# Shifted window attention: attended values computed token-major beside their row sums, instead of normalised probabilities and head-major values

**Profiler page.** How to read it: one execution, slowest core, us unless ns; L and a number is a source line. 1 busy time by engine, 2 the same in 40 slices (tenths; PEclk the granted TensorE clock), 3 DMA queues, 4 the chain that set the end, 5 groups by cost and what they waited for, 6 DMA issues and landing times.

```text
span 1167.3 us, 44316 instructions
## 1 busy us (share of the span) xinstructions
PE 1097.0 (94%) x16806; PEld 752.4 (64%) x16806; DVE 868.4 (74%) x3148; ACT 743.9 (64%) x2429; POOL 623.5 (53%) x939
## 2 busy tenths in 40 slices
PE   6988989999999979999999999999999999999997
PEld 3446855555555557777777776777777764567765
DVE  5974678999999978989989985555555556776764
ACT  0126869999999945665665655555555556655453
POOL 6012458888888844666666664333333332355545
PEclk9998989999999999999999999999999999899999
DMA  7000000000000000000000000000000000000000
GB/s 249 1 1 1 2 2 2 0 0 0 0 0 0 1 2 4 1 0 0 0 0 0 0 2 2 2 2 2 3 2 2 1 2 1 1 12 20 9 18 19
DMA packets 10864, 10.67 MB, mean 9 GB/s; under 512 B 9232, under 2 KB 9872, under 8 KB 10640
## 3 DMA queue, kind: packets, MB, share of 16 engines
q1 hardware_dynamic: 10768, 9.35, 2.7%
HBM read 7.25 MB, written 2.10 MB: 8 GB/s over the span
## 4 chain that ended last, share of the span: by engine, by line
PE 56%; ACT 21%; DVE 12%; issue 7%; POOL 2%; DMA 0%; SPq 0%; ACTq 0%; DVEq 0%; POOLq 0%
ACT big L789 15%; PE bank L1535 9%; PE bank L1898 6%; PE bank L1919 5%; PE bank L1530 5%; DVE big L1351 3%; PE bank L1518 3%; PE bank L159 3%; PE bank L1199 2%; PE bank L1660 2%; PE bank L1240 2%; PE bank L1220 2%; DVE big L1387 2%; PE bank L1230 2%; PE bank L1191 2%
## 5 line engine op out<-in xcount | busy, mean ns | idle before, releaser
L789 ACT ACTIVATE big<-big 128x128 f32<-128x128 f32 x512 | 212.5, 561 | 2.7 <-DVE big L842 2.5
L789 ACT ACTIVATION_READ_ACCUMULATOR big<-big 128x1 f32 x512 | 168.3, 360 | 0.0
L620 POOL TENSOR_TENSOR big<-big 128x512 f32<-128x512 f32 x128 | 132.8, 1040 | 44.4 <-DVE big L831 43.3
L1628 POOL TENSOR_TENSOR big<-g_a,g_b 64x64 f32<-64x64 f32 x128 | 45.4, 355 | 159.2 <-DVE g_a L1618 159.2
L842 DVE CUSTOM_DVE_ANT_0 big<-bank,cst 128x128 f32<-128x128 f32 x512 | 117.9, 286 | 2.9 <-issue 2.9
L1071 POOL TENSOR_TENSOR big<-big 128x512 f32<-128x512 f32 x64 | 66.7, 1042 | 92.3 <-DVE big L1367 92.3
L1609 DVE TENSOR_TENSOR_SCAN g_t<-g_zero_r,bank 128x128 f32<-128x128 f32 x128 | 53.9, 421 | 83.1 <-ACT g_zero_r L1582 83.1
L1582 ACT ACTIVATE g_zero_r<-bank,g_bias 128x64 f32<-128x64 f32 x128 | 40.8, 318 | 88.4 <-PE bank L1535 88.4
L738 PEld LDWEIGHTS bank<-cst,big 128*128 128x128 f32 x512 | 55.7, 141 | 63.7 <-POOL big L620 24.8
L1824 POOL TENSOR_TENSOR big<-big 128x512 f32<-128x512 f32 x48 | 60.9, 1269 | 59.8 <-DVE big L2042 57.3
L738 PE MATMUL bank<-cst,big 128*128 128x128 f32 x512 | 82.4, 283 | 6.2 <-POOL big L620 3.6
(11 more groups left out here) (272 smaller groups left out, 3082.4 us busy)
## 6 DMA issues: line engine op xcount, KB each, us to landing
cst<-consts_dram SPq DMA_DIRECT2D x1, 3364.5 KB, 14.0
out_dram<-h SPq DMA_DIRECT2D x8, 256.0 KB, 2.6
big<-x_dram SPq DMA_DIRECT2D x3, 512.0 KB, 5.7
cst<-consts_dram SPq DMA_DIRECT2D x3, 256.0 KB
big<-x_dram SPq DMA_DIRECT2D x1, 513.0 KB, 4.1
big<-consts_dram SPq DMA_DIRECT2D x4, 96.0 KB, 2.2
cst<-consts_dram SPq DMA_DIRECT2D x4, 48.0 KB, 1.9
g_ih_exchanged<-consts_dram SPq DMA_DIRECT2D x2, 96.0 KB, 7.4
```

The costliest lines, as they stand in the source:

```text
L620: nc.gpsimd.tensor_tensor(P, P, a_rs[t % 4].unsqueeze(2).to_broadcast([128, 4, 128]), ALU.mult).then_inc(a_n_r, 1)
L789: m = nc.scalar.activation(P, P, ACT.Exp, bias=a_mx[tb % 4][:, k:k + 1], scale=-1.0, accum_out=a_sm[tb % 4][:, k:k + 1])
```

**Starting point.**

| what | value |
|---|---|
| time, median of 3 | 1169.22 us (1167.97 to 1169.92) |
| the profiled execution's own time, and its span | 1169.1 us, 1167.3 us |
| exponentials of the window attention, first to last | 162.1 to 409.8 us |
| one turn of the loop taken as a stretch, 361.50 to 376.90 us | 15.40 us |
| busy in it: ACT, PE, DVE, POOL | 15.40, 15.04, 14.33, 12.88 us |
| granted TensorE clock in it | 1.00 |
| in it: L842 on DVE x33, mean | 287 ns |
| in it: L620 on POOL x8, mean | 1040 ns |
| L686, scores of a pair, from 362.64 us, 8 records | 1.14 us |
| L716, projection of a pair, from 364.48 us to the next product at 365.09 us, 16 records | 0.61 us |
| L691, the unread product, from 368.10 us to the next weight load at 369.09 us | 0.99 us |

**Reference program.**

```python
xw = xp.reshape(Bb * nW, WINDOW, C)
qkv = xw @ qkv_weight.T + qkv_bias
qkv = qkv.reshape(Bb * nW, WINDOW, 3, HEADS, hd).transpose(2, 0, 3, 1, 4)
q, k, v = (qkv[0], qkv[1], qkv[2])
attn = jnp.einsum('whqd,whkd->whqk', q * scale, k)
...
attn = attn + jnp.transpose(rpb, (2, 0, 1))[None]
...
attn = jax.nn.softmax(attn, axis=-1)
out = jnp.einsum('whqk,whkd->wqhd', attn, v).reshape(Bb * nW, WINDOW, C)
out = out @ proj_weight.T + proj_bias
```

**Change tried.**

- The values get 16 columns a head instead of 32: 8 channels and, in column 8, a one. The probabilities' transpose becomes the stationary operand, in halves of 64 tokens, and the values with their ones the moving one, so a product has 9 columns and gives tokens by (channels and row sum).
- The row sums of ACT's exponentials, DVE's inversions of them for each four heads, and POOL's multiplications of the probabilities go. DVE inverts 16 sums of a pair at once and multiplies the pair's output by them as it takes it out of PSUM.
- The output of a pair is transposed by TensorE (slot 3), copied by ACT (slot 0), and projected by one product instead of eight.
- The keys are taken out of PSUM by ACT (slot 1) instead of DVE. ACT now copies the transposes of even groups of heads, DVE those of odd ones.
- Transposes and products follow the exponentials one slot earlier. `unread` goes. Eight small DMAs of setup go.

The core of the diff (semaphore names, setup and the waits at the ends of the stage are left out):

```diff
-                nc.vector.memset(a_v[0], 0.0).then_inc(a_setup, 1)
+                nc.vector.memset(a_v[0], 1.0).then_inc(a_setup, 1)
...
-    a_v, a_kz = lane(512, 512), lane(1024, 512)
-    a_oT = lane(1536, 512)
+    a_v, a_kz = lane(512, 256), lane(1024, 512)
+    a_oT, a_o, a_rs = lane(1536, 128), lane(1664, 128), lane(1792, 16)
...
+    a_out = bank(6)[:, 0:144].rearrange("p (h d) -> p h d", d=9)
...
-        def normed(i, t):
-            pool.wait_ge(a_rs_r, i * 8 + (t + 1))
-            P = a_P[t % 4].rearrange("p (j k) -> p j k", j=4)
-            nc.gpsimd.tensor_tensor(P, P, a_rs[t % 4].unsqueeze(2).to_broadcast([128, 4, 128]), ALU.mult).then_inc(a_n_r, 1)
...
-        def unread(i, l):
-
-            pe.wait_ge(a_mx_r, i * 8 + (4 * l + 1))
-            nc.tensor.matmul(scores_bank(0), eye, c("a_bias", 0, 512), start=True, stop=True)
-
         def attended(i, t):
             l, u = t // 4, t % 4
             if u % 2:
+                pe.wait_ge(a_ptd_r, i * 4 + (t // 2 + 1))
+            else:
                 pe.wait_ge(a_pta_r, i * 4 + (t // 2 + 1))
-            else:
-                pe.wait_ge(a_ptd_r, i * 4 + (t // 2 + 1))
             if u == 0:
                 pe.wait_ge(a_v_r, i * 2 + (l + 1))
-
-                pe.wait_ge(a_oT_r, i * 2 + (l + 2))
+                if l or exists(i, -1):
+                    pe.wait_ge(a_o_r, i * 2 + l)
             for j in range(4):
-                m = nc.tensor.matmul(bank(6)[32 * j:32 * j + 32, 128 * u:128 * u + 128], a_v[l][:, 128 * u + 32 * j:128 * u + 32 * j + 32],
-                                     a_PT[t % 4][:, 128 * j:128 * j + 128], start=True, stop=True)
+                for half in (0, 64):
+                    m = nc.tensor.matmul(a_out[half:half + 64, 4 * u + j, :], a_PT[t % 4][:, 128 * j + half:128 * j + half + 64],
+                                         a_v[l][:, 16 * (4 * u + j):16 * (4 * u + j) + 9], start=True, stop=True)
             m.then_inc(a_av_r, 1)
 
+        def outT(i, l):
+            n = i * 2 + l
+
+            pe.wait_ge(a_o_r, n + 1)
+            if exists(i, l, N2 - 2):
+                pe.wait_ge(a_k_r, n + 3)
+            else:
+                pe.wait_ge(a_k_r, NP)
+            nc.tensor.transpose(bank(3)[:, 256:384], a_o[l], eye).then_inc(a_ot_r, 1)
+
         def project(i, l):
 
             pe.wait_ge(a_oT_r, i * 2 + (l + 1))
 
             pe.wait_ge(a_h_r, i * 2 + (l + 1))
-            for s in range(2):
-                for g in range(2):
-                    for half in (0, 64):
-                        m = nc.tensor.matmul(bank(3)[half:half + 64, 128 + 64 * s:192 + 64 * s],
-                                             a_oT[l][:, 128 * (2 * s + g) + half:128 * (2 * s + g) + half + 64], a_pp[:, 64 * g:64 * g + 64],
-                                             start=(g == 0), stop=(g == 1))
-            m.then_inc(a_pr_r, 1)
+            nc.tensor.matmul(bank(3)[:, 128:256], a_oT[l], c("a_p"), start=True, stop=True).then_inc(a_pr_r, 1)
...
-            if u == 3 and exists(i, 0):
-                unread(i, l)
-            ib, tb = back(i, t, 3)
+            ib, tb = back(i, t, 2)
             if exists(ib, 0):
-                pe.wait_ge(a_n_r, ib * 8 + (tb + 1))
+                pe.wait_ge(a_e_r, ib * 8 + (tb + 1))
                 if tb % 2:
-                    pe.wait_ge(a_ptd_r, ib * 4 + (tb // 2 + 1))
+                    pe.wait_ge(a_pta_r, ib * 4 + (tb // 2 + 1))
                 elif tb or exists(ib, -1):
-                    pe.wait_ge(a_pta_r, ib * 4 + tb // 2)
+                    pe.wait_ge(a_ptd_r, ib * 4 + tb // 2)
                 for k in range(4):
                     m = nc.tensor.transpose(bank(4)[:, 128 * k:128 * (k + 1)], a_P[tb % 4][:, 128 * k:128 * (k + 1)], eye)
                 m.then_inc(a_pt_r, 1)
-            ib, tb = back(i, t, 4)
+            if u == 3:
+                ij, lj = (i, 0) if l else (i - 1, 1)
+                if exists(ij, 0):
+                    outT(ij, lj)
+            ib, tb = back(i, t, 3)
             if u and exists(ib, 0):
...
+        def keys(i, l):
+            act.wait_ge(a_qkv_r, i * 2 + (l + 1))
+            nc.scalar.activation(a_k[l], bank(3)[:, 0:128], ACT.Identity, bias=c("a_bk")).then_inc(a_k_r, 1)
...
-            nc.scalar.copy(a_v[l].rearrange("p (h d) -> p h d", d=32)[:, :, 0:8],
+            nc.scalar.copy(a_v[l].rearrange("p (h d) -> p h d", d=16)[:, :, 0:8],
...
-                    m = nc.scalar.activation(P, P, ACT.Exp, bias=a_mx[tb % 4][:, k:k + 1], scale=-1.0, accum_out=a_sm[tb % 4][:, k:k + 1])
+                    m = nc.scalar.activation(P, P, ACT.Exp, bias=a_mx[tb % 4][:, k:k + 1], scale=-1.0)
                 m.then_inc(a_e_r, 1)
-            ib, tb = back(i, t, 3)
-            if tb % 2 and exists(ib, 0):
+            if u == 0 and exists(i, -1):
+                act.wait_ge(a_ot_r, i * 2 + (l - 1))
+                nc.scalar.copy(a_oT[l], bank(3)[:, 256:384]).then_inc(a_oT_r, 1)
+            ib, tb = back(i, t, 2)
+            if tb % 2 == 0 and exists(ib, 0):
                 act.wait_ge(a_pt_r, ib * 8 + (tb + 1))
+                if tb >= 4 or exists(ib, -1):
+                    act.wait_ge(a_av_r, ib * 8 + (tb - 3))
                 nc.scalar.copy(a_PT[tb % 4], bank(4)).then_inc(a_pta_r, 1)
+            if u == 1 and exists(i, l, N2 - 1):
+                keys(i + l, 1 - l)
...
-        def keys(i, l):
-            v.wait_ge(a_qkv_r, i * 2 + (l + 1))
-            nc.vector.tensor_scalar(a_k[l], bank(3)[:, 0:128], c("a_bk"), None, ALU.add).then_inc(a_k_r, 1)
+        def normed(i, l):
+            n = i * 2 + l
+            v.wait_ge(a_av_r, i * 8 + (4 * l + 4))
+            nc.vector.reciprocal(a_rs[l], a_out[:, :, 8]).then_inc(a_rs_r, 1)
+            v.wait_ge(a_rs_r, n + 1)
+            nc.vector.tensor_tensor(a_o[l].rearrange("p (h d) -> p h d", d=8), a_out[:, :, 0:8], a_rs[l].unsqueeze(2).to_broadcast([128, 16, 8]),
+                                    ALU.mult).then_inc(a_o_r, 1)
 
         def slot(i, t):
             l, u = t // 4, t % 4
-            ib, tb = back(i, t, 2)
-            if exists(ib, 0):
-                v.wait_ge(a_e_r, ib * 8 + (tb + 1))
-                nc.vector.reciprocal(a_rs[tb % 4], a_sm[tb % 4]).then_inc(a_rs_r, 1)
...
-            ib, tb = back(i, t, 3)
-            if tb % 2 == 0 and exists(ib, 0):
+            ib, tb = back(i, t, 2)
+            if tb % 2 and exists(ib, 0):
                 v.wait_ge(a_pt_r, ib * 8 + (tb + 1))
                 if tb >= 4 or exists(ib, -1):
                     v.wait_ge(a_av_r, ib * 8 + (tb - 3))
                 nc.vector.tensor_copy(a_PT[tb % 4], bank(4)).then_inc(a_ptd_r, 1)
-            if u == 3:
+            if u == 2:
                 ij, lj = (i, 0) if l else (i - 1, 1)
                 if exists(ij, 0):
-                    v.wait_ge(a_av_r, ij * 8 + (4 * lj + 4))
-                    if exists(ij, -1):
-                        v.wait_ge(a_pr_r, ij * 2 + (lj - 1))
-                    nc.vector.tensor_copy(a_oT[lj], bank(6)).then_inc(a_oT_r, 1)
+                    normed(ij, lj)
```

More of the change, by code:

```diff
@@ L484, in stage1b_dve @@
                 setup3_last_dve(v, 1)
-                stage2_dve(v, start=0)
             g = group(s, 7)
@@ L505, in stage1b_dve @@
             if s == ND + 2:
-                nc.vector.memset(a_v[1], 0.0).then_inc(a_setup, 1)
+                nc.vector.memset(a_v[1], 1.0).then_inc(a_setup, 1)
             if 0 <= s < ND:
@@ L546, in build @@
     xs, xT, a_q, a_k = lane(0, 128), lane(128, 128), lane(256, 128), lane(384, 128)
-    a_v, a_kz = lane(512, 512), lane(1024, 512)
-    a_oT = lane(1536, 512)
+    a_v, a_kz = lane(512, 256), lane(1024, 512)
+    a_oT, a_o, a_rs = lane(1536, 128), lane(1664, 128), lane(1792, 16)
     def four(at, cols):
         return [big[k // 2][:, at + cols * (k % 2):at + cols * (k % 2 + 1)] for k in range(4)]
[L553 to L559, removed]
+    a_P, a_PT, a_mx = four(3072, 512), four(4096, 512), four(5120, 4)
+    a_bqs, a_pb, a_m4 = sb("a_bqs", [128, 1]), sb("a_pb", [128, 128]), sb("a_mask4", [128, 4])
+    a_out = bank(6)[:, 0:144].rearrange("p (h d) -> p h d", d=9)
+    (a_xs_r, a_t_r, a_xT_r, a_qkv_r, a_q_r, a_v_r, a_k_r, a_kz_r, a_sc_r, a_mx_r, a_e_r, a_rs_r, a_o_r, a_pt_r, a_ptd_r, a_pta_r,
+     a_av_r, a_ot_r, a_oT_r, a_pr_r, a_h_r) = (sem("2_" + n) for n in (
+         "rows", "rowsT", "rowsT_copied", "qkv", "q_ready", "v_ready", "k_ready", "k_spread", "scores", "max", "exp", "rsum", "heads_out",
+         "pT", "pT_copied_by_vector", "pT_copied_by_scalar", "attended", "heads_outT", "heads_outT_copied", "projected", "h_written"))
+    m_loaded, LOADED7 = sem("more_consts_loaded"), 17 * 16
     a_setup, a_pb_ps, a_pb_r = sem("2_constants"), sem("2_pb_product"), sem("2_pb")
@@ L627, in slot @@
             l, u = t // 4, t % 4
-            ib, tb = back(i, t, 2)
-            if exists(ib, 0):
-                normed(ib, tb)
             if u == 2 and exists(i, l, N2 - 1):
@@ L769, in rows @@
```

(15 more changed lines are left out.)

**After the run.** Run time went up by 5.5%.

| what | before | after |
|---|---|---|
| time, median of 4 runs | 1169.57 us (1167.97 to 1169.97) | 1235.65 us (1223.54 to 1239.8) |
| ratio, 95% interval | 1 | 1.0548 (1.0521 to 1.0575) |
| profiled execution: own time, span | 1169.1, 1167.3 us | 1237.87, 1236.0 us |
| granted TensorE clock, mean over the span | 0.985 | 0.924 |
| one turn of the attention's loop, from one of ACT's squares (L284) to the next | 15.35 us, mean of 13 | 16.47 us at a clock of 1.00, up to 23.84 us |

The kernel became 5.5% slower, more than the range of the prediction allowed. The granted clock is the share of TensorE's full clock (2.4 GHz) that the profile records: 1.00 is full, 0.50 is the lower level of 1.2 GHz, and a value between them is a stretch with both.

A forecast was written before the change was run, and what follows sets the result against it. The prediction took a cycle of waits through ACT's keys as the bound: 8.0 us a pair, 16.0 a turn against 15.4. Sixteen turns add 10 us, a shorter pipeline gives back 2 us: 1177 us, range 1156 to 1192 us.

The forecast's parts named there:

- The direction: Whole kernel: chance 0.56 of slower by over 0.2%, 0.09 within 0.2%, 0.35 faster by over 0.2%.
- the wait that it rested on: ACT takes the keys before the next exponentials and must wait for the product that makes them.
- ACT was the limit before, and stopped being it: Attention turn: ACT busy 15.40 of 15.40 us before, needing some 11.7 us after; work alone would allow 14 us.
- A cycle through the keys sets the turn: Attention loop: waits from PE's products through ACT's keys, exponentials and copy take 8.0 us a pair, 16.0 a turn.
- the exponentials: ACT, in the cycle: four exponentials without sums take 0.96 us, at an estimated 0.24 us each.
- the new products: PE, in the cycle: products with twice the loads take 0.47 us a slot against 0.37 before, entering the sum twice.
- ACT's copy: ACT, in the cycle after the four exponentials: the PSUM copy takes 0.84 us.
- one group of four transposes: PE, in the cycle: transposes ahead of the products take 0.59 us.
- that side: Faster outcome: with quicker exponentials and products, or ACT ahead of the keys, a turn takes 14.4 us, the kernel 1153 us.
- The clock: PE: less work may lower its clock, which was 1.00, and that would cost more; no size given.

**Why the prediction failed.**

The prediction was 1177 us, with a range of 1156 to 1192 us; the time was 1235.65 us. The direction was right, and so was the wait that it rested on. The size was wrong, because the clock was left out of the sum: with the clock held by putting the unread product back, the changed kernel took 1184.59 us, inside the range.

**ACT was the limit before, and stopped being it: right.** It was busy all of a turn's 15.4 us, and is busy 13.65 of 16.47 us after, at full clock. The estimate had been 11.7 us, with exponentials without sums at 0.24 us from start to start; four of them took 1.16 us from their start to the copy behind them, 0.29 us each. Dropping the sums took 0.09 us off each, not 0.14.

**A cycle through the keys sets the turn: right, and shown.** ACT, not DVE, now takes the keys ahead of four exponentials and of the copy that frees PE's bank. It waits 1.15 us for the product that makes them, and PE then waits 1.08 us for ACT. The prediction gave this cycle 8.0 us a pair, 16.0 us a turn; a turn at full clock took 16.47 us. Two terms were taken too small: the exponentials (4 x 0.05 us a pair), and the new products, 0.57 us from the start of 16 passes to the next product where 0.47 us was taken, twice in the cycle. ACT's copy was taken too large: 0.62 us from its start to that of the transposes behind it, where 0.84 us, the recorded duration of the old copy, had been taken; and one group of four transposes took 0.50 us of the 0.59. So a pair took 8.08 us. The pair that also holds ACT's square, 0.31 us to the next start and left out of the cycle's sum, took 8.39 us. With the keys put back on DVE, and otherwise only a wait added that the queries then need, a turn took 14.86 us, and the kernel 1169.98 us. The prediction had named that side too: 14.4 us a turn if PE's work alone counts, and PE was busy 14.37 us of it.

The Trainium skill, in "TensorE: Matmul & The Clock Gate", section "LDWEIGHTS (loading the stationary operand)", says that a weight load's time goes by its columns, whatever the number of rows. The trace of the kernel before agrees on the rows: ahead of products with 512 moving columns, loads of 32 rows by 128 columns (L686) and of 128 by 128 (L691) took about the same (the last figure before the final bar is the mean in ns):

```profile
L686 PEld LDWEIGHTS bank<-big 32*128 32x128 f32 x16 | 0.6, 182 | 0.8 <-issue 0.8
...
L691 PEld LDWEIGHTS bank<-cst 128*128 128x128 f32 x4 | 0.6, 188 | 0.4 <-issue 0.4
```

On the columns it shows recorded means of 108, 137 and 140 ns for loads of 32, 64 and 128 columns (L704, L716, L738), which rise, but not in proportion; for the size of the effect these measurements count. In the new products 16 loads of 64 columns fill 0.55 of the 0.57 us, and they took the same 0.55 us when 32 columns moved instead of 9. Making these products narrow on the moving side thus made them hardly cheaper, 0.64 against 0.66 us recorded.

**The clock: the step that failed.** The prediction said in two short clauses that less work on PE may lower its clock and that this "would cost more", and gave it neither a price nor room in the range. It is the larger part of the outcome. The changed kernel swung between the two clock levels through the whole attention. At 1.00 a turn took 16.47 us, at 0.54 it took 23.78 us with PE busy 23.17 us of it. Over 14 turns 47.7 of 63.4 us were lost in this way, and 15.7 us by the longer turn at full clock. Less work on PE wasn't the reason by itself either: the kernel before with only its unread product taken out left PE busy 78.25 of 91.52 us, and the clock stayed at 1.00. In the changed kernel, putting that product back, in the 1.1 us in which PE waited, kept the clock at 1.00 and the time at 1184.59 us, 51 us less, with a turn still of 16.49 us.

**What made the clock fall** was three parts of the change together. Taking any one of them back gave back most of the loss.

- PE's waits for ACT behind the keys. With the keys on DVE these waits of about 1.1 us went (none over 0.3 us from 205 us until the stage ran out), the clock stood at 0.50 only for some 24 us at the start of the stage and again as it ran out, and the time was 1169.98 us.
- The missing unread product. Put back into those waits it kept the clock at 1.00. Its absence alone did nothing of the kind: without it the kernel before took 1171.18 us at a clock of 1.00 from 200 to 400 us, and there too PE waited once a pair, for POOL, up to 1.15 us.
- The narrow products. With the waits left as they were and 32 moving columns in place of 9, the clock was 1.00 but for short dips, and the time 1188.46 us, 47 us less than with 9 columns.

PE's busy share doesn't show it. The old design without its unread product was busy 78.25 of 91.52 us at a clock of 1.00; the changed kernel was busy 14.25 of 16.47 us, just as much, and lost the clock. From 255 to 275 us it was busy 19.45 of 20 us and the clock stayed at 0.50.

The Trainium skill, in the same page's section "A second HAM failure mode: psum-queue depth-cycling", tells of a kernel whose TensorE idles in very short pieces between groups of matmuls, and whose clock swings between its two levels because of it. The changed kernel's trace agrees: no wait of PE was over 1.2 us, there was about one a pair, and the clock swung, with the long stretches at 0.50 beginning near 250 us and again 140 us later. Two other runs here had such waits and no such swing: the same order with 32 moving columns, and the kernel before without its unread product.

So the main cause of 1169.57 us becoming 1235.65 us is the move of the keys to ACT, ahead of its exponentials: undoing it alone took 65.7 us off. Some 51 us of the 66 us are the clock, which fell through PE's waits for ACT together with the 9-column products and the missing unread product; 15 us are the longer turn, 16.47 in place of 15.35 us. The rest of the redesign shortened the turn, so at a held clock the move itself cost more than these 15 us: 23 us with products 32 columns wide (1188.46 against 1165.11 us). The redesign without the move, and with products 32 columns wide, took 1165.11 us (ratio 0.9944, 0.9923 to 0.9965): 4.6 us less than the kernel before beside it (1169.73 us), of the 6.4 us that 16 turns of 14.95 us in place of 15.35 us would give.

**What stays open.** Why, with the keys on DVE and 9 columns, the clock falls at the start of the stage and then holds until its end was seen in a trace but not taken apart. Moving columns between 9 and 32 weren't tried. Neither were the keys at a later place on ACT: that their place ahead of the exponentials does the harm, and not their being on ACT at all, is read from the timeline and not shown by a run.

**What to carry to other kernels.**

When an engine's work moves to another one, look for what it must wait for there, and what stands behind it in that engine's program: here an instruction that waited 1.15 us for a product stood ahead of exponentials that were ready. When a saturated engine is relieved, the next limit may be a cycle of waits that no busy time shows (no engine was busy more than 14.25 of the 16.47 us), so sum the cycle before trusting the busy shares. And when a change makes TensorE's products narrow or takes some away, price the kernel at the lower clock too, and give that a place in the range: here the same 197 instructions took 14.25 us of PE at a clock of 1.00 and 23.17 us at 0.54.

**What the runs showed of the hardware beyond that.**

- The clock swung although no wait of PE was over 1.2 us, with products of 9 columns. With the same waits and 32 columns it only dipped in two of 13 turns, and with the old 128-column products and waits of up to 1.15 us it stayed at 1.00 from 200 to 400 us.
- 32 moving columns cost almost what 9 do: 0.66 and 0.64 us recorded for 16 passes of 64 stationary columns, and 14.95 against 14.86 us a turn with the keys on DVE.
- The unread product was worth 51 us where PE waited (1235.65 to 1184.59 us). Where PE had no such wait it brought nothing, 1169.98 against 1171.63 us: its 0.8 us a turn stand against one stretch at half clock.
